# Attention output bias: added on GpSimd to the second norm's rows instead of a TensorE product per token tile

## The edit

The bias product and its preparation go. GpSimd adds the bias to both tiles of `x_kept` in one instruction for a batch, once TensorE has turned those rows, and VectorE's `x3_residual` waits for that. The room of `bout3` in SBUF stays as a gap.

```diff
-            def split_bout(n):
-                ...
-                    nc.gpsimd.tensor_copy(bout3[:, :], bout[:, :]).then_inc(at["bout3"], 1)
-                ...
@@ prepare
-                elif n < 14:
-                    split_bout(n - 7)
@@
+            def biased_x2(b):
+                if live(b, BATCHES):
+                    pool.wait_ge(at["tr"], b + 1)
+                    nc.gpsimd.tensor_tensor(x_kept[:, b, :, :], x_kept[:, b, :, :], bout[:, :].unsqueeze(1).to_broadcast([P, TILES, D]),
+                                            ALU.add).then_inc(at["x2_bias"], 1)
+
@@ GpSimd's attention_step(s)
                 x2_root(s - 1)
                 low_x2(s - 2)
                 x2_residual(s)
+                biased_x2(s - 3)
@@ GpSimd's attention_first
                 x2_root(3)
+                biased_x2(0)
                 answers_sum(4)
                 x2_residual(4)
                 low_x2(3)
                 x2_root(4)
+                biased_x2(1)
                 answers_sum(5)
                 x2_residual(5)
+                biased_x2(2)
@@ VectorE's x3_residual(b)
                     dve.wait_ge(at["out"], b + 1)
-                    dve.wait_ge(at["x2"], b + 1)
+                    dve.wait_ge(at["x2_bias"], b + 1)
@@ TensorE's attention_rows(b)
-                    if b == 0:
-                        pe.wait_ge(at["bout3"], 7)
                     pe.wait_ge(at["att"], b + 1)
                     for t in range(TILES):
                         dst = ps[:, 3, t * D:(t + 1) * D]
-                        mm(dst, ones_bf[:, :], bout3[:, :], start=True, stop=False)
-                        last = mm(dst, att[:, t * P:(t + 1) * P], wout[:, :], start=False, stop=True)
+                        last = mm(dst, att[:, t * P:(t + 1) * P], wout[:, :], start=True, stop=True)
                     last.then_inc(at["out"], 1)
```

More of the change, by code:

```diff
@@ L165, in build @@
         out_b3 = sb("out_b3", [P, D], bf16)
-        bout3 = sb("bout3", [P, D], bf16)
+        sb("gap_after_out_b3", [P, D], bf16)
         tiny3 = sb("tiny3", [P, 2], bf16)
@@ L344, in build @@
         at = sems("at", "ones sum1 res mv rstd x2 tr x2T lo qk st v_mm v_tok"
-                  " kf kp qf qp kv_mm kv_turned kv nd rden att out bout3 tiny3"
+                  " kf kp qf qp kv_mm kv_turned kv nd rden att out x2_bias tiny3"
                   " res3 mv3 rstd3 x3 tr3 x3_hi x3_lo")
```

## The computation

```python
x = _layernorm(x + _L0_attn_ref(x, ...))
x = _layernorm(x + _L0_ffn_ref(x, ...))        # the second norm: x2
x = _layernorm(x + _L1_attn_ref(x, ...))       # the third norm: x3
x = _layernorm(x + _L1_ffn_ref(x, ...))

def _L1_attn_ref(x, Wqkv, bqkv, Wout, bout, omega):
    ...
    out = numerator / (denominator + 1e-06)
    out = out.transpose(0, 2, 1, 3).reshape(b, n, d)
    return out @ Wout + bout
```

## Where the time went without the edit

| what | before |
|---|---|
| median time of 3 runs | 332.32 us (331.63 to 333.79) |
| the profiled execution's own time | 332.26 us |
| its span in the trace | 330.4 us |
| granted TensorE clock | 0.992 of full speed |
| busy: PE, DVE, ACT, POOL | 306.8, 249.4, 189.6, 161.7 us |

### One profiled run, no edit

The page is one execution under the profiler, slowest core; times in us unless marked ns, Lnnn a source line. Parts: engine busy times, 40 slices in busy tenths (PEclk is TensorE's granted clock), DMA queues, the critical chain, the costliest instruction groups (busy, mean ns, idle before and its releaser), DMA issues.

```text
span 330.4 us, 8922 instructions
## 1 busy us (share of the span) xinstructions
PE 306.8 (93%) x2917; PEld 279.0 (84%) x2917; DVE 249.4 (75%) x852; ACT 189.6 (57%) x401; POOL 161.7 (49%) x221
## 2 busy tenths in 40 slices
PE   6999999988898799999999999998989999999992
PEld 4888988978797799998987767775879999999992
DVE  3777888878896478689864899878996678766844
ACT  3245876654464356465477556654667676767333
POOL 0032677867877776985786654212022243324200
PEclk9999999999999899999999999999999999999998
DMA  7993011121137425222501300000000000000001
GB/s 208 400 415 113 16 35 34 34 57 48 50 79 198 160 77 188 61 72 70 157 24 38 118 2 4 2 3 3 2 0 2 17 3 16 16 16 0 17 19 36
DMA packets 17051, 23.22 MB, mean 70 GB/s; under 512 B 3440, under 2 KB 14448, under 8 KB 16224
## 3 DMA queue, kind: packets, MB, share of 16 engines
q1 hardware_dynamic: 14016, 17.84, 17.3%
q0 software_dynamic: 2272, 4.69, 4.1%
q10 hardware_dynamic: 720, 0.14, 0.2%
HBM read 16.93 MB, written 6.73 MB: 72 GB/s over the span
## 4 chain that ended last, share of the span: by engine, by line
PE 52%; DVE 15%; issue 5%; POOL 3%; DMA 2%; ACT 2%; SPq 0%; DVEq 0%; POOLq 0%
PE ps L2104 9%; PE ps L2105 9%; PE ps L1931 5%; PE ps L2168 3%; PE ps L1695 3%; PE ps L1697 3%; PE ps L1696 3%; PE ps L1917 2%; PE ps L2026 2%; PE ps L2035 2%; PE ps L2048 2%; DMA routed<-sb_rows_of,sb_row 2%; PE ps L2065 2%; DVE sb_work L1504 2%; PE ps L2001 1%
## 5 line engine op out<-in xcount | busy, mean ns | idle before, releaser
L2104 PE MATMUL ps<-sb_w_hi,sb_fh_hi 128*128 128x256 f32 x256 | 61.0, 283 | 1.3 <-DVE sb_w_lo L957 0.6
L2105 PE MATMUL ps<-sb_w_lo,sb_fh_hi 128*128 128x256 f32 x256 | 59.7, 278 | 0.0
L2104 PEld LDWEIGHTS ps<-sb_w_hi,sb_fh_hi 128*128 128x128 f32 x256 | 48.2, 188 | 2.4 <-issue 1.1
L2105 PEld LDWEIGHTS ps<-sb_w_lo,sb_fh_hi 128*128 128x128 f32 x256 | 48.2, 188 | 0.0
L493 POOL DMA_INDIRECT routed<-sb_rows_of,sb_row x32 | 32.0, 999 | 11.8 <-issue 8.7
L643 POOL TENSOR_TENSOR sb_w_lo<-sb_x_in,sb_w_hi 128x256 fp32r<-128x256 f32 x24 | 17.5, 757 | 34.9 <-DVE sb_w_hi L1627 34.9
L1931 PE MATMUL ps<-sb_w,sb_stage 128*128 x234 | 33.3, 280 | 0.0
L477 POOL TENSOR_TENSOR sb_veps_h<-sb_mv_h,sb_eps 128x2 f32<-128x2 f32 x16 | 5.0, 312 | 51.4 <-DVE sb_mv_h L970 46.0
L1931 PEld LDWEIGHTS ps<-sb_w,sb_stage 128*128 128x128 f32 x234 | 29.8, 195 | 0.1
L595 POOL DMA_INDIRECT answers<-sb_stage x24 | 24.1, 1005 | 11.0 <-ACT sb_stage L777 5.1
L1695 PE MATMUL ps<-sb_w_hi,sb_rT_hi 128*128 x78 | 28.8, 370 | 0.2 <-ACT sb_stage L771 0.2
(11 more groups left out here) (307 smaller groups left out, 925.0 us busy)
## 6 DMA issues: line engine op xcount, KB each, us to landing
sb_stage<-in_w SPq DMA_DIRECT2D x2, 1408.0 KB, 13.7
sb_stage<-routed SPq DMA_DIRECT2D x24, 65.0 KB, 1.9
sb_w<-in_w SPq DMA_DIRECT2D x1, 1536.0 KB, 18.2
sb_x_in<-in_x_tok SPq DMA_DIRECT2D x1, 1024.0 KB, 9.3
sb_x_in<-in_ff_h SPq DMA_DIRECT2D x1, 1024.0 KB, 6.3
sb_xT_in<-in_ff_h SPq DMA_DIRECT2D x1, 1024.0 KB, 5.0
sb_got_first<-answers SPq DMA_DIRECT2D x4, 256.0 KB, 3.4
sb_w<-answers SPq DMA_DIRECT2D x4, 256.0 KB, 3.6
```

Source lines behind the costliest of these rows:

```text
L2104: mm(dst, w_hi, x_hi, start=start, stop=False)
L2105: last = mm(dst, w_hi, x_lo, start=False, stop=stop and exact)
```

## On the chip

New time over old: 1.0068, so slower.

| | before | after |
|---|---|---|
| median of 41 runs each | 332.46 us | 334.20 us |
| ratio after / before, 95% interval | | 1.0068 (1.0046 to 1.0090) |
| profiled execution: own time, span | 332.26, 330.4 us | 333.46, 331.5 us |
| its mean granted TensorE clock | 0.992 | 0.997 |
| busy: PE, DVE, ACT, POOL | 306.8, 249.4, 189.6, 161.7 us | 304.1, 251.7, 189.6, 164.0 us |

A forecast was written before the change was run, and what follows sets the result against it. In eight attention steps of about 7 us TensorE carried most of the chain, VectorE nearly full. Terms -1.5 + 0.7 + 0.9 = +0.1 us gave 332.4 us, between 330.7 and 334.0, 91% for within 1%.

The forecast's parts named there:

- product gone from the chain: Attention steps: first bias product and the gap between output products leave TensorE's chain, 0.21 us a batch, seven batches, -1.5 us.
- batch 1's addition ahead of batch 5's residual: Early attention, GpSimd's queue: the addition delays that residual by 0.8 us, so VectorE waits about 0.7 us on the chain.
- collisions of the additions with VectorE: VectorE's normalisations beside GpSimd's additions, releasing TensorE's transposes: three collisions on the chain at about 0.3 us, +0.9 us.
- the removed preparation: GpSimd's expert phase: the seven preparing operations that go were on no chain; no term in the sum.

## Afterwards

### Why the prediction was wrong

The forecast was 332.4 us, in effect no change, with a range up to 334.0 us. The kernel takes 334.2 us, 0.68% more than before (0.46 to 0.90%), about 2.3 us. The main cause is that GpSimd's eight additions of the bias cost more than 2 us of the attention stage, partly by holding back a residual that VectorE waits for and more by slowing VectorE's normalisations, while the product that they replace returned at most 0.45 us. The stage is the time from TensorE's transposes of batch 2's rows to the MLP's first product, in one profiled execution each: 54.11 us before the change, 56.26 us with it, and 53.66 us with the product gone and no additions. Of the 2.60 us between the last two, about 0.4 us is not the additions': a load from DRAM that GpSimd waits for early in the stage landed 0.42 us later in that execution.

The step that failed is the size of what TensorE gives back, and behind it the size of the collisions:

| term | forecast | measured in the stage |
|---|---|---|
| product gone from the chain | -1.5 us | -0.45 us |
| batch 1's addition ahead of batch 5's residual | +0.7 us | +0.7 us |
| collisions of the additions with VectorE | +0.9 us | +1.5 us |
| load from DRAM later in the profiled execution | none | +0.4 us |
| sum | +0.1 us | +2.15 us |

**The gain from TensorE, forecast at 1.5 us: mis-sized, it is 0.45 us at most.** This is the largest error, 1.05 of the 2.05 us between the forecast sum and the stage. The prediction took 0.21 us for a batch and counted seven of eight batches. With the product left out and nothing put in its place, four output passes took 0.64 us, where products and passes had taken 0.77 us: 0.13 us a batch. The passes by themselves had taken 0.56 us, so each batch lost 0.08 us of the gain to them; that the first of them now pays the start of the group is my reading, and no run shows it. And only three of the steps between the third norm's transposes got shorter. In two others VectorE's normalisation released TensorE, and the gain turned into waiting (0.17 us where there had been none, 0.50 for 0.36 us). The load was 0.20 us earlier in that execution, so part of the 0.45 us may be its own. With the product put back beside the additions, the stage grew by only 0.13 us: what the product is worth depends on whether VectorE is late.

**The addition ahead of batch 5's residual, forecast at 0.7 us: right.** The moments of batch 5 began 12.92 us into the stage with the whole change and 11.81 us without additions; without the 0.42 us of the load that is 0.7 us. It is the place in the queue and not the traffic: an instruction that holds GpSimd as long but moves next to no data, put there in place of this one addition, made them begin 0.76 us later than with the addition moved behind the residual, with the load at the same moment. (That run's timed ratio, from four executions, was higher than its stage explains, so this rests on the trace.) That VectorE's own wait came to 0.69 us, just as forecast, is partly luck: GpSimd's residual ended 0.94 us later than before and not 0.8 us, and VectorE, slowed by the addition, was itself 0.15 us later. Moving the addition behind the residual saved 1.07 to 1.13 us, more than the 0.7 us, because VectorE's masked product then started 0.02 us ahead of a GpSimd instruction and took 0.29 us; it had taken 0.64 us before the change too, so those 0.36 us are no cost of the change.

**The collisions, forecast at 0.9 us: right in kind, but 1.5 us.** The prediction said three collisions on the chain at 0.3 us. There were four, and each cost more: four pairs of the third norm's normalisations took 0.47 us more each (1.54 for 1.07, 1.07 for 0.60 us), and part of that was hidden. Against the kernel without additions the first pair cost its 0.47 us and the rest of the stage 1.02 us. In the later steps traffic is the cause, not GpSimd's time: with an instruction of the same length on two columns in place of each addition, the pairs of batches 2 and 3 took 0.60 us and the steps were those without additions; with the real additions moved ahead of GpSimd's low part, into the stretch in which VectorE reads PSUM, they were at 0.60 us too.

The Trainium skill has this rule in "SBUF — State Buffer", section "Who interferes with whom": a VectorE instruction with two SBUF inputs contends with a GpSimd instruction that reads SBUF, and one with at most one SBUF input, outside the 2-port modes, does not. The traces agree: the normalisations (rows and a broadcast factor, both in SBUF) and the masked product of two SBUF tensors (0.31 to 0.65 us) were slowed, while beside an addition the moments' first pass (0.47 to 0.49 us) and a product with one input in PSUM (0.42 us) kept their time. The additions both read and write SBUF, so these runs don't tell the two apart. The Trainium skill also says, in the same page's section "SBUF: two separate sides", that whichever of two such instructions starts first holds the shared ports for the whole instruction, while the other is blocked. The masked product agrees as to the order: it took 0.29 us when it started 0.02 us first, and 0.64 to 0.67 us when GpSimd's did. The two-column instruction put in place of the additions doesn't fit "the whole instruction": it reads two small SBUF tensors and lasted 0.74 us, and the pair that started 0.11 us behind it took its usual 0.60 us.

The forecast that the removed preparation was on no chain was not tested by itself. Nothing shows a gain from it: of the executions whose clock was 0.91 between 100 and 120 us, those with the preparation reached the stage at 175.94 and 176.99 us, and those without it at 177.43 and 177.46 us.

### What to carry to other kernels

When a product leaves TensorE, count only the steps in which no other engine would have released TensorE within the time saved, and price the product by the whole group and not by its own row: 0.77 us became 0.64 us, not 0.56 us. When GpSimd gets a new SBUF instruction, ask two things apart: what stands behind it in its queue, and what VectorE reads at that moment. Place it behind the work that VectorE waits for and beside instructions of VectorE that read PSUM: batch 1's addition moved later saved 1.1 us, and the others moved ahead of the low part gave back 0.72 us behind the third norm's first transposes. Before two stages are compared, look for a wait on a DMA in them: here it moved them by up to 0.4 us from one execution to another.

### What the hardware showed that was not expected

A pair of normalisations of 128x128 beside one GpSimd addition of 128x256 grew by the same 0.47 us each time, from 0.60 to 1.07 us and, where another GpSimd instruction of that size was already beside it, from 1.07 to 1.54 us. GpSimd itself lost little: its additions took 0.72 to 0.78 us. Which of the two started first decided who paid: a VectorE product that began 0.02 us ahead of GpSimd's residual kept its 0.29 us and the residual took 0.85 us instead of 0.73 us; with GpSimd first, the product took 0.64 us. An instruction on 128x2 that held GpSimd for 0.74 us left the pair of normalisations beside it at its 0.60 us.
